# Moving one projection in four to other PSUM banks, and reordering the start of a fused attention and expert kernel

### What is the reference?

```python
q = jnp.einsum('bsd,qd->bsq', x, wq); kv_latent = jnp.einsum('bsd,ld->bsl', x, w_kv_down)
k, v = kv_latent @ w_k_up.T, kv_latent @ w_v_up.T          # 16 heads of 64
q = q * cos + _rotate_half(q) * sin                        # the same for k
scores = jnp.einsum('bhsd,bhtd->bhst', q, k) / jnp.sqrt(jnp.float32(D)) + causal
out = jnp.einsum('bhst,bhtd->bhsd', softmax(scores), v)
attn = jnp.einsum('bsq,dq->bsd', out, wo)
combine = _route(xn, gate)                                 # tokens x 16, four not zero
moe_out = jnp.einsum('te,eth->th', combine, jnp.einsum('eti,eih->eth', silu(up), expert_down))
shared = silu(xn @ shared_up) @ shared_down
x = x + attn + moe_out + shared
```

### What was edited?

Projections with k % 4 == 2 write banks 6 and 7 rather than 4 and 5, and products with k % 4 == 3 write bank 4 rather than 6. The waits follow the banks: the moved projection waits for the rope copy out of bank 7, the moved products for the first short maximum, the short scores with k % 4 == 0 for the copy of the output out of bank 4, and the rope piece for the moved projection's scaled rows. The combine weights are transposed (in bank 7) and copied before the third shared block's down product rather than before the fourth's. The first pass's six rope pieces go from steps 0 to 5 to steps 3 to 8. The last piece of each stack of queries and keys is issued one group earlier.

```diff
 def early_pieces(w, k):
-    return [sum(EARLY[:w]) + k] if k < EARLY[w] else []
+    first = 0 if w else 3
+    return [sum(EARLY[:w]) + k - first] if first <= k < first + EARLY[w] else []
...
+def proj_bank(k, a):
+    return (6 if k % 4 == 2 else 4) + a
+def out_bank(k):
+    return 4 if k % 4 == 3 else 6
...
-                if k % 8 == 0 and 1 <= unit_of(k) < UNITS:
-                    stack_half(unit_of(k), 1, 1)
+                n = unit_of(k + 1)
+                if (k + 1) % 8 == 0 and 1 <= n < UNITS:
+                    stack_half(n, 1, 1)
...
-                if b == BLOCKS:
+                if b == BLOCKS - 1:
                     pe.wait_ge(consts_cast, 1)
                     pe.wait_ge(comb_done, 1)
+                    pe.wait_ge(first_dve, 3)
                     for half in range(B):
-                        last = nc.tensor.transpose(ps[:, 5, half * P:(half + 1) * P],
+                        last = nc.tensor.transpose(ps[:, 7, half * P:(half + 1) * P],
...
                     if k > LAG + 2:
-                        pe.wait_ge(scaled_done, 4 * (k - LAG - 2))
+                        pe.wait_ge(scaled_done, 4 * (k - LAG - 2 - (k % 4 == 0)))
+                    if k > LAG + 2 and k % 4 == 0:
+                        pe.wait_ge(o_done, k - LAG - 1)
...
+                if out_bank(k) == 4:
+                    pe.wait_ge(max_done, min(4 * (k + LAG + 1) + 1, 4 * GRPS))
                 for at, (r, kb) in enumerate(packed_blocks(k)):
                     for a in range(2):
-                        to = ps[HD * a:HD * a + HD, 6, (r // 2) * P:(r // 2 + 1) * P]
+                        to = ps[HD * a:HD * a + HD, out_bank(k), (r // 2) * P:(r // 2 + 1) * P]
...
-                pe.wait_ge(max_done, min(4 * (k + LAG + 2) + 2, 4 * GRPS))
+                if proj_bank(k, 0) == 6:
+                    pe.wait_ge(rope_act, min(k + LAG + 1, PIECES * UNITS - LATER))
+                else:
+                    pe.wait_ge(max_done, min(4 * (k + LAG + 2) + 2, 4 * GRPS))
...
-                        last = nc.tensor.matmul(ps[:, 4 + a, c * P:(c + 1) * P],
+                        last = nc.tensor.matmul(ps[:, proj_bank(k, a), c * P:(c + 1) * P],
...
+                    if k > LAG and proj_bank(k - LAG - 1, 1) == 7:
+                        pe.wait_ge(scaled_done, 4 * (k - LAG))
                     rotary(e)
...
-                if b == BLOCKS:
+                if b == BLOCKS - 1:
                     act.wait_ge(combT_pe, 1)
-                    copy(combT[:], ps[:, 5, 0:B * P].rearrange("p (h n) -> p h n", h=B)).then_inc(combT_done, 1)
+                    copy(combT[:], ps[:, 7, 0:B * P].rearrange("p (h n) -> p h n", h=B)).then_inc(combT_done, 1)
...
-                copy(oT[k % 2][:], ps[:, 6, 0:2 * P]).then_inc(o_done, 1)
+                copy(oT[k % 2][:], ps[:, out_bank(k), 0:2 * P]).then_inc(o_done, 1)
...
-                        copy(scaled[k % 2][:, a, 1 - c, :], ps[:, 4 + a, c * P:(c + 1) * P],
+                        copy(scaled[k % 2][:, a, 1 - c, :], ps[:, proj_bank(k, a), c * P:(c + 1) * P],
```

### Where does the old version spend its time?

The page is one execution under the profiler, slowest core; times in us unless marked ns, Lnnn a source line. Parts: engine busy times, 40 slices in busy tenths (PEclk is TensorE's granted clock), DMA queues, the critical chain, the costliest instruction groups (busy, mean ns, idle before and its releaser), DMA issues.

```text
span 497.3 us, 12275 instructions
## 1 busy us (share of the span) xinstructions
PE 458.0 (92%) x4356; PEld 333.8 (67%) x4356; DVE 414.6 (83%) x863; ACT 364.4 (73%) x960; POOL 308.4 (62%) x257
## 2 busy tenths in 40 slices
PE   2898999997699999999999999999999999999875
PEld 2666777764376776777676767776777777666664
DVE  5693756648999999999999999998999999999950
ACT  2664132236698888889888889898888889888862
POOL 1013602300778889888988988898889888522242
PEclk9999899999899999999999999999999999999997
DMA  9712653700888889888888988888999989899883
GB/s 263 214 37 71 197 165 129 277 21 3 211 260 247 257 246 273 245 237 255 256 255 244 246 247 258 236 242 250 273 270 262 264 250 259 259 259 260 237 232 99
DMA packets 58877, 109.01 MB, mean 219 GB/s; under 512 B 10161, under 2 KB 17473, under 8 KB 58689
## 3 DMA queue, kind: packets, MB, share of 16 engines
q1 hardware_dynamic: 56256, 106.78, 74.7%
q10 hardware_dynamic: 2560, 1.45, 1.0%
HBM read 14.23 MB, written 1.18 MB: 31 GB/s over the span
## 4 chain that ended last, share of the span: by engine, by line
PE 70%; DVE 14%; issue 7%; DMA 4%; SPq 3%; ACT 1%; DVEq 0%; POOLq 0%; POOL 0%; ACTq 0%
PE ps L469 21%; PE ps L428 19%; PE ps L375 6%; DVE zig L814 6%; PE ps L482 5%; PE ps L512 5%; PE ps L495 5%; DVE prob L801 5%; SPq L248 2%; PE ps L377 2%; PE ps L378 1%; DMA acc<-x 1%; PE ps L391 1%; DMA qk<-roped 1%; PE ps L410 1%
## 5 line engine op out<-in xcount | busy, mean ns | idle before, releaser
L633 ACT ACTIVATE prob<-prob,negmax 128x1024 f32<-128x1024 f32 (+7 forms) x256 | 197.4, 772 | 30.3 <-DVE negmax L801 27.3
L801 DVE CUSTOM_DVE_ANT_0 prob<-ps,mask 128x1024 f32<-128x1024 f32 (+7 forms) x256 | 181.7, 746 | 21.4 <-PE ps L428 20.6
L814 DVE STREAM_TRANSPOSE zig<-prob 128x1152 f32<-128x1152 f32 x128 | 175.6, 1373 | 0.2 <-issue 0.2
L870 POOL TENSOR_TENSOR prod<-raw,rope 128x1024 f32<-128x1024 f32 x53 | 125.6, 2370 | 63.0 <-ACT raw L538 32.7
L428 PE MATMUL ps<-qk 64*128 64x512 f32 (+3 forms) x768 | 143.4, 504 | 7.9 <-DVE negmax L801 5.7
L469 PE MATMUL ps<-fastT,latp 128*64 128x128 f32 x2304 | 142.1, 278 | 1.4 <-DMA fastT<-zig 1.4
L469 PEld LDWEIGHTS ps<-fastT,latp 128*64 128x64 f32 x2304 | 126.5, 138 | 10.6 <-DMA fastT<-zig 1.6
L888 POOL TENSOR_TENSOR acc<-acc,scaled 128x256 f32<-128x256 f32 x128 | 93.6, 731 | 50.0 <-ACT scaled L538 45.0
L428 PEld LDWEIGHTS ps<-qk 64*128 64x128 f32 x768 | 66.3, 186 | 65.9 <-issue 47.5
L879 POOL TENSOR_TENSOR roped<-prod 128x512 f32<-128x512 f32 x64 | 84.3, 1316 | 35.1 <-DVE prod L703 30.5
L538 ACT ACTIVATE scaled<-ps,rden 128x128 f32<-128x128 f32 x256 | 73.1, 368 | 22.8 <-PE ps L482 21.5
(11 more groups left out here) (104 smaller groups left out, 260.7 us busy)
## 6 DMA issues: line engine op xcount, KB each, us to landing
fastT<-zig SPq DMA_DIRECT2D x256, 288.0 KB, 4.7
qk<-roped SPq DMA_DIRECT2D x32, 512.0 KB, 5.5
spread<-comb SPq DMA_DIRECT2D x64, 128.0 KB, 2.9
rope<-c_rope SPq DMA_DIRECT2D x1, 1536.0 KB, 11.1
acc<-x SPq DMA_DIRECT2D x2, 512.0 KB, 5.3
wq_raw<-wq ACTq DMA_DIRECT2D x1, 512.0 KB, 6.3
wo_raw<-wo ACTq DMA_DIRECT2D x1, 512.0 KB, 7.2
down<-e_down SPq DMA_DIRECT2D x1, 512.0 KB, 7.9
```

The costliest lines, as they stand in the source:

```text
L633: nc.scalar.activation(row, row, ACT.Exp, bias=negmax[:, col:col + 1], scale=-1.0, accum_out=den[:, col:col + 1]).then_inc(exp_done, 1)
L801: nc.vector.tensor_tensor_reduce(row_sb(k, r), row_ps(k, r), mask[:, S - width:], -1.0, 3e38, ALU.add, ALU.min, accum_out=negmax[:, col:co ...
L814: nc.vector.transpose(zig[k % ZIGS][:, :, a].rearrange("p c b n -> p b c n"), prob[k % 2][a][:].rearrange("p (b c n) -> p b c n", b=QB + 1 ...
L870: nc.gpsimd.tensor_tensor(prod[:, e % 2], raw[:, e % 2].unsqueeze(2).broadcast_to([P, 2, 2, QW]), turns(e), ALU.mult).then_inc(rope_pool, 1)
```

### What were the times without the change?

| what | before |
|---|---|
| median of 3 runs | 499.74 us (499.51 to 504.91) |
| the profiled execution | 499.52 us, its span 497.3 us |
| TensorE matmul busy over the span | 458.0 us (92%) |
| VectorE busy | 414.6 us (83%) |
| ScalarE busy | 364.4 us (73%) |
| TensorE, VectorE, ScalarE busy of 200 to 270 us | 68.77, 65.31, 61.36 of 70 us |
| TensorE, VectorE, ScalarE busy of 40 to 70 us | 27.98, 15.91, 8.63 of 30 us |

### What was expected?

TensorE was taken to set the pace through the attention groups, its idle mostly the projection waiting for VectorE's row maxima. Attention steps 2.8 plus front 1.5, about 4 us, gave 495.6 us, range 492.0 to 499.8.

### Faster or slower?

Run time went down by 1.4%.

| what | before | after |
|---|---|---|
| median time | 499.62 us (499.43 to 504.91, 4 runs) | 492.43 us (490.37 to 498.23, 4 runs) |
| ratio, 95% interval | | 0.9856 (0.983 to 0.9882) |
| the profiled execution's span | 497.3 us | 490.3 us |
| TensorE, VectorE, ScalarE busy of 200 to 270 us | 68.77, 65.31, 61.36 us | 69.14, 66.28, 61.96 us |

The kernel is faster by 1.4%. The ratio leaves out disturbed executions, which the ranges and medians still hold.

The account below looks back on a forecast made before the run.

Parts of the forecast that it names:

- within 1%: Whole kernel: the time stays within 1% of before, chance 0.60; faster by over 1% had 0.35, slower 0.05.
- The query steps: Attention steps with a query rope piece: longer rope work covers the output copy, some 0.4 us kept, six give 2.4 us.
- The key steps: Attention steps with a key rope piece: the output copy bars an earlier start of the scores; six give about 0.4 us.
- The front: Before the attention: combine copy 1.7 us earlier, idle before third rope piece 2.0 to about 1 us; 1.5 us counted.
- The stack piece: Last piece of each query and key stack, issued a group earlier: lies off the path, no gain counted.
- The way to slower, at 503 us: Output copy, queued behind a ScalarE exponential, holds short scores 0.4 us in all sixteen groups and eats the front's gain.

### Why was the prediction right, and which terms were too small?

The forecast was 495.6 us, faster by 4; measured were 492.43 us, faster by 7.2. The direction and the main path were right. All three terms of the sum, the steps with a query piece, those with a key piece and the front, were too small. The time lies only 0.4 us above the lower end of the stated range, 492.0, and the outcome that was given most, within 1%, did not come. There is luck in it too: two stretches that no term covered, the start of the attention and the end of the kernel, came out at +1.0 and -0.8 us and nearly cancel.

In what follows groups are timed by VectorE's reciprocals, of which there is one for each of the 64 groups, numbered from 0.

The main cause of the measured gain is the bank change: between group 5 and group 52 it takes 4.6 us of the 7.0 by which the span fell (272.26 to 267.70 us), and with the banks changed alone it takes 4.7 there, with the rest of the kernel as it was. The time of that kernel fell by 3.8 us (1.7 to 5.9). TensorE sets the pace in most of these steps (before, it is busy 68.77 of the 70 us from 200 to 270 us), and in one step of four its projection had to wait until VectorE had read the wide short rows out of the two banks that the projection writes. With two other banks the projection follows the scores at once, and the step is then set by ScalarE's copy of the output. The Trainium skill says in "Perfetto Trace Analysis", section Optimization Strategy, that a gap which repeats on the engine that should be saturated can mean that there is not enough SBUF or PSUM for the next tile. The trace agrees: a wait of 0.41 us in each fourth step of TensorE went when the projection was given other banks.

**The query steps, forecast at 0.4 us each.** It was said that in a step with a query rope piece the output copy is over before the next scores, so that the removed wait is kept. The copy is over, but only just: it now ends at 245.01 us and the scores begin at 245.15, as close behind it as in the steps where they wait for it. The wait stays removed, and the size was off: 0.58 us each, 3.5 us for the six where 2.4 was said. A kernel with the banks moved for these steps alone took 268.53 us between groups 5 and 52, and not the 269.7 that the same worth for every moved projection would give (272.26 less 0.24 for one odd step and half of 4.7). The term was mis-sized because the idle time in the row of the waiting matmul was taken as the price. (The forecast's mean of 0.45 us mixed twelve waits of 0.41 us in the moved steps with seven of 0.19 to 0.61 us in the last groups, where VectorE sets the pace.) From scores to projection the time fell by 0.57 us (2.61 to 2.04), against 0.41 recorded, and the products followed the projection 0.11 us sooner; the projection's first weight load now begins 0.11 us ahead of it, where it was 0.03, which may be why. About 0.08 us came back at the next scores, which the copy holds. The Trainium skill, "Perfetto Trace Analysis", section Tensor Engine Instruction, says that a TensorE instruction's end in the profile is estimated and not observed, and that weight loads can be pulled ahead of matmuls. The trace agrees: the projection now starts at 241.34 us and its weight loads at 241.23, both ahead of the end that the row of the scores gives, 241.51 (239.30 + 2.21).

**The key steps, forecast at 0.06 us each.** It was said that in a step with a key rope piece the copy of the output bars the scores from starting earlier, because the copy ends when it does. The barrier is there: the trace after shows the scores idle for 0.41 us behind the copy. But the copy itself came earlier, 5.35 us after the step's first scores rather than 5.50, since before it had waited for the products to end and these now end sooner. Each key step gave 0.20 us, 1.2 in all where 0.4 was said. The failing step is that the copy's end was taken as it stood. ScalarE's exponential ended 0.06 us before the copy began, but TensorE's last product ended just as late (271.44 us by its row) and held the copy as well. With the product out of the way the copy begins 5.35 us after the first scores in both kinds of step, both take 5.85 or 5.86 us, and each gained what it stood above that: 6.44 and 6.05 us before.

**The front, forecast at 1.5 us.** The first reciprocal came 2.64 us earlier. Of this the combine weights, turned a block earlier, bring 0.8 us, in other profiles up to 1.7: with them the stretch from the first expert matmul to the first reciprocal is 75.7 to 76.6 us in five profiles, the latter in this one, and 77.4 with the old front when the clock stays whole. The rest is the clock dip behind the 2.0 us of idle time, 1.7 us long in its effect (79.1 against 77.4 us, the latter from one profile), which came in two of the three profiles with the old front and in none of the five with the new one. The 76.6 us hold another dip, 0.69 from 115 to 120 us, which the second profile of the same kernel does not have (76.1 us). It was said only that the matmuls "may recover". That moving the rope pieces makes the idle shorter was wrong: with the weights ahead alone TensorE idled 0.24 and 0.46 us, with the rope pieces moved too 0.60 to 0.71. In timed runs the two front parts together showed no gain by themselves (ratio 1.001, 0.9966 to 1.0055) and the weights alone 0.5% (0.9953, 0.9914 to 0.9993); what the front is worth in an average execution is not settled.

**The stack piece, said to lie off the path.** This is the last of the four transfers that stack a unit's queries and keys, issued a group earlier by the change. It is not off the path even in the profile before: there the scores waited 0.17 us for that of another unit, and the step of group 43 took 5.68 us where its like took 5.44. For the last unit the step that waits for it took 5.61 us before and 5.58 after. In three of six profiles with the piece at its old place that step took 0.4 to 3.0 us longer; with the piece a step ahead, in none of two, too few to call the wait gone. It is worth an amount that differs from one execution to the next, and part of the 3.2 us between forecast and result may be that.

**What was in no term.** A clock dip at groups 3 and 4 cost the profiled execution of the changed kernel 1.0 us (granted clock 0.66 from 127 to 137 us, 0.83 before); when the same kernel ran again, the clock there was 0.83 and the loss was gone (27.38 us from group 0 to group 5, with 27.40 before and 28.42 in the first profile). The end, from the last reciprocal on, was 0.8 us shorter. In the three profiles that have both the new banks and the earlier weights it took 17.4 to 17.8 us, in the five others 18.3 to 19.2: in those five TensorE's clock fell behind a late wait for a DMA, and 36 products took 3.24 to 3.85 us, in the three they took 2.19. Whether the change brings that about or chance does stays open.

**The way to slower, at 503 us,** had the output copy hold the scores 0.4 us in all sixteen groups. It does so in the six key steps, but there it only gives back part of what the step had gained; in the query steps it holds them by less than 0.1 us. Two waits of 1.28 us in the last groups cost nothing, since VectorE's 5.31 us set the step there before and after. No moved step became longer than it was.

### What carries over to other kernels?

Price a wait by the starts of the instructions around it, and ask what sets the step once the wait is gone: the idle time in the row was 0.41 us in two kinds of step, and the worth 0.59 us in one and 0.19 in the other, since both came down to the same 5.85 us. When a bank is exchanged, look in the same step for the reader that the other bank brings, and ask whether that reader's own start moves along with the change; here the wait moved to the output copy, whose own start came forward by 0.15 us. A transfer that lands just in time in one profile may land late in the next: one came late in three of six, and cost up to 3 us. That issuing it earlier cures this is not shown by two profiles.

### What did the runs show of the hardware that was not expected?

In the front, after 2.0 us without matmuls, TensorE's granted clock fell in two of three profiles, to 0.72 on average of the next 6 us, that is, partly to the lower of its two levels, 1.2 of 2.4 GHz; in the third, after 1.94 us, it stayed at 1.00. After 0.24 to 0.71 us at the same place it did not fall in any of five. The same code can thus differ by 1.7 us in its front (77.4 and 79.1 us). The Trainium skill says in "TensorE: Matmul & The Clock Gate", section What's actually happening, that the same kernel can run a different number of its matmuls at the low clock from run to run. The fronts of 77.4 and 79.1 us, with the same instructions and the clock at 1.00 and 0.72, agree.

The length of the idle time alone does not tell. At the start of the attention, where TensorE waits twice for VectorE, 1.77 to 2.18 us each, the clock fell in all eight profiles. Near the end it fell behind waits of 1.28 to 1.62 us in five profiles, and did not in three others behind waits of 1.01, 1.30 and 1.50.

A transfer of the same kind at the same place, the last stack piece of the last unit, made TensorE wait 0.45 us in one execution, 1.0, 2.3 and 3.1 in others, and not at all in two, with the 16 DMA engines 89% busy on average between 130 and 485 us of the kernel before.
